# Biases, weights and halves around two feed-forward stages, identity matmuls on TensorE, and another order of double steps

### What is the reference?

```python
x = hidden_states                                    # (16, 1024, 256); 16 heads of 16
x = x + attn_a(layernorm(x))                         # gated relative position bias, out @ Wo.T + bo
x = x + ffn(layernorm(x))
x = x + attn_b(layernorm(x))                         # causal, low-rank q and kv, rope, out @ Wout + bout
x = x + ffn(layernorm(x))

def ffn(lhs, rhs):
    lhs_scale = max(max|lhs| over a token, 1e-12) / 127
    rhs_scale = max(max|rhs| over a column, 1e-12) / 127
    q_lhs = clip(round(lhs / lhs_scale), -127, 127)
    q_rhs = clip(round(rhs / rhs_scale), -127, 127)
    return (q_lhs @ q_rhs) * lhs_scale * rhs_scale
```

### What does the change do?

- Wo and bo (Wout and bout for the tail) are kept in tensors that live for the whole kernel and are loaded in the third turn of the attention ahead. The residual is kept for both items; in C it is loaded in the third turn, and GpSimd adds the bias to it half by half in the fourth to seventh turn. In the middle both residuals are loaded at its start, and the bias is added in four halves.
- In a normalisation VectorE takes the first half, ScalarE the second. Maxima and quotients go half by half; the clamp moves behind the turn: VectorE clamps while it copies the turned operand out of PSUM, in place of ScalarE's copy and of the separate clamp.
- TensorE multiplies the identity (512 columns, bf16) into a bank that nobody reads: 20 times ahead of the first spread of middle and tail, 12 times ahead of the turn of item 0, and in the tail of item 1 too.
- In a double step of A both maxima come behind the scores (before, one came ahead of them), on VectorE and ScalarE likewise.

The diff, cut to its core:

```diff
...
+        self.wo, self.bo, self.wo_in, self.bo_in = keep("wo", [P, KE, E], F32), keep("bo", [P, E], F32), wo_in, bo_in
         self.item = keep("item", [P, KE, N], F32)
...
+class Residual:
...
+    def __init__(self, x, x_in, biased):
+        self.x, self.x_in, self.biased = x, x_in, biased
+
+    def load(self, eng, src, n):
+        eng.dma_start(self.x[:, n], src[n].rearrange("(t p) c -> p t c", p=P)).then_inc(self.x_in[n], 16)
+
+    def add_bias(self, pool, shared, turn, n, half):
+        tokens = slice(half * NT // 2, (half + 1) * NT // 2)
+        pool.wait_ge(shared.bo_in, 16 * turn)
+        pool.wait_ge(self.x_in[n], 16 * turn)
+        pool.tensor_tensor(self.x[:, n, tokens], self.x[:, n, tokens],
+                           shared.bo[:].unsqueeze(1).to_broadcast([P, NT // 2, E]), ALU.add).then_inc(self.biased, 1)


 class Front:
...
                         if n > 0:
                             store_group(sp, *before(b, hg))

+                    if n == 2 and following_residual:
+                        for item in range(B):
+                            following_residual[0].load(sp, following_residual[1], item)
+                    if n == 2:
+                        wo_dram, bo_dram = next_weights
+                        sp.dma_start(shared.wo[:], wo_dram.rearrange("(k p) n -> p k n", p=P)).then_inc(shared.wo_in, 16)
+                        sp.dma_start(shared.bo[:], bo_dram.rearrange("(o n) -> o n", o=1).broadcast_to([P, E])).then_inc(shared.bo_in, 16)
+
                     if not (isinstance(b, int) and b == B - 1 and hg >= HG - 2):
                         b2, h2 = following(*following(b, hg))
                         if (b2, h2) == (B - 1, 0):
...
+                        following_residual[0].add_bias(pool, shared, 2, (n - 3) // 2, (n - 3) % 2)


...
                         maxima = [] if causal else planned(i, b, hg)
-                        for m in maxima[:2]:
+                        for m in maxima[:1]:
...
                                            ACT.Exp).then_inc(s_exp, 1)
...
+                        for m in maxima[1:]:
...
                         maxima = planned(i, b, hg)
-                        if len(maxima) > 1:
+                        if causal and len(maxima) > 1:
...
                             pe.wait_ge(s_ld[coming % SETS], 16 * loads * (coming // SETS + 1 - early_one))
-                        if len(maxima) > 1:
+                        if causal and len(maxima) > 1:
...
                     sp.dma_start(oT[:], o[n].rearrange("(k p) n -> p k n", p=P)).then_inc(o_in, 16)
-                    wait_past(sp, s_x1, 2 * n)
-                    sp.dma_start(x[:], xin[n].rearrange("(t p) c -> p t c", p=P)).then_inc(x_in, 16)
...

-                add_bias(0)
-                for b in range(B - 1):
-                    add_bias(b + 1)
-                    if following:
+                if following:
+                    for b in range(B):
+                        for half in range(2):
+                            residual.add_bias(pool, shared, turn, b, half)
+                    for b in range(B):
                         low_parts(b)
-                if following:
-                    low_parts(B - 1)

             @block.vector
...
-                def normalise(dst, src, w, turn, s_one, s_two, s_three):
+                def normalise(dst, src, w, turn, s_one, s_two, s_moved, s_three):
                     v.wait_ge(s_one, turn + 1)
                     v.reciprocal(rstd[:, w], sd[:, w]).then_inc(s_two, 1)
                     v.wait_ge(s_two, turn + 1)
-                    for t in range(NT):
+                    v.scalar_tensor_tensor(out=shift[:, w], in0=mv[:, w, :, 0], scalar=-1.0, in1=rstd[:, w],
+                                           op0=ALU.mult, op1=ALU.mult).then_inc(s_moved, 1)
+                    for t in halves[0]:
                         i = v.tensor_scalar(dst[:, t, :], src[:, t, :], mv[:, w, t, 0:1], rstd[:, w, t:t + 1],
                                             ALU.subtract, ALU.mult)
                     i.then_inc(s_three, 1)


-                def scale_heads(n):
+                def scale_heads(n, k):
                     if n == 0:
                         v.wait_ge(rest_of.item_in, 32)
                     else:
                         v.wait_ge(o_in, 32 * n)
-                    for k in range(KE):
-                        v.wait_ge(s_spread, KE * n + k + 1)
-                        v.tensor_tensor(oT[:, k, :], oT[:, k, :], ps[:, 2 + k, :], ALU.mult).then_inc(s_on, 1)
+                    v.wait_ge(s_spread, KE * n + k + 1)
+                    v.tensor_tensor(oT[:, k, :], oT[:, k, :], ps[:, 2 + k, :], ALU.mult).then_inc(s_on, 1)

                 def first_residual(n):

-                    v.wait_ge(s_xb, n + 1)
                     for half in range(2):
+                        v.wait_ge(s_xb, 2 * B * (turn - 1) + 2 * n + half + 1)
                         tokens = slice(half * NT // 2, (half + 1) * NT // 2)
                         wait_past(v, s_y, 2 * n + half + 1)
-                        v.tensor_tensor(x1[:, tokens], yp[:, tokens], x[:, tokens], ALU.add).then_inc(s_x1, 1)
+                        v.tensor_tensor(x1[:, tokens], yp[:, tokens], x[:, n, tokens], ALU.add).then_inc(s_x1, 1)
                         wait_past(v, s_x1, 2 * n + half + 1)
                         for t in halves[half]:
                             i = v.bn_stats(st[:, 0, t, :], x1[:, t, :])
...
                 def quotients(n):
-                    v.wait_ge(s_norm, n + 1)
-                    v.tensor_reduce(amax[:], h[:], AX_X, ALU.max, apply_absolute_value=True).then_inc(s_scale, 1)
-                    v.wait_ge(s_scale, 3 * n + 1)
-                    v.tensor_scalar(scale[:], amax[:], 1e-12, 1.0 / QMAX, ALU.max, ALU.mult).then_inc(s_scale, 1)
-                    v.wait_ge(s_scale, 3 * n + 2)
-                    v.reciprocal(inv[:], scale[:]).then_inc(s_scale, 1)
-
-                    v.wait_ge(s_scale, 3 * n + 3)
-
                     wait_past(v, s_yb, 2 * n)
-                    for half in halves:
-                        for t in half:
+                    for half in range(2):
+                        tokens = slice(half * NT // 2, (half + 1) * NT // 2)
+                        v.wait_ge((s_norm, s_norm_b)[half], n + 1)
+                        v.tensor_reduce(amax[:, tokens], h[:, tokens], AX_X, ALU.max,
+                                        apply_absolute_value=True).then_inc(s_scale, 1)
+                        v.wait_ge(s_scale, 6 * n + 3 * half + 1)
+                        v.tensor_scalar(scale[:, tokens], amax[:, tokens], 1e-12, 1.0 / QMAX,
+                                        ALU.max, ALU.mult).then_inc(s_scale, 1)
+                        v.wait_ge(s_scale, 6 * n + 3 * half + 2)
+                        v.reciprocal(inv[:, tokens], scale[:, tokens]).then_inc(s_scale, 1)
+                        v.wait_ge(s_scale, 6 * n + 3 * half + 3)
+                        for t in halves[half]:
                             i = v.tensor_scalar(y[:, t, :], h[:, t, :], inv[:, t:t + 1], ROUND, ALU.mult, ALU.add)
                         i.then_inc(s_q, 1)
-                    for half in range(2):
-                        v.wait_ge(s_q, 2 * n + half + 1)
-                        part = y[:, half * NT // 2:(half + 1) * NT // 2, :]
-                        v.tensor_scalar(part, part, ROUND + QMAX, ROUND - QMAX, ALU.min, ALU.max).then_inc(s_clamp, 1)
+
+
+                def clamp_operand(b, half):
+                    cols = slice(half * BANK, (half + 1) * BANK)
+                    v.wait_ge(s_tb, 2 * b + half + 1)
+                    wait_past(v, s_f, 2 * b)
+                    v.tensor_scalar(yT[:, :, cols], turned_operand(b)[:, half], QMAX, -QMAX, ALU.min, ALU.max).then_inc(s_yT, 1)


...

                 def second_norm(b):
                     statistics(xo, 1, b, s_x2, 2 * (b + 1), s_stats2, s_aggr2)

                     wait_past(v, s_tr, KE * b)
-                    normalise(h2, xo, 1, b, s_sd2, s_rstd2, s_norm2)
-
-                scale_heads(0)
+                    normalise(h2, xo, 1, b, s_sd2, s_rstd2, s_shift2, s_norm2)
+
+                scale_heads(0, 0)
+                scale_heads(0, 1)
                 rest_of.invert(v)
                 first_residual(0)
                 quantised(0)
-                scale_heads(1)
+                clamp_operand(0, 0)
+                scale_heads(1, 0)
+                clamp_operand(0, 1)
+                scale_heads(1, 1)
                 second_residual(0)
                 if following:
                     second_norm(0)
                 v.wait_ge(s_x2, 2)
                 first_residual(1)
                 quantised(1)
+                clamp_operand(1, 0)
+                clamp_operand(1, 1)
                 if following:
                     v.wait_ge(w_in, 16 * n_weights)
                     rotate(0, 0)
...

```

(95 more changed lines are left out.)

### What does the profiler show before the change?

The page is one execution under the profiler, slowest core; times in us unless marked ns, Lnnn a source line. Parts: engine busy times, 40 slices in busy tenths (PEclk is TensorE's granted clock), DMA queues, the critical chain, the costliest instruction groups (busy, mean ns, idle before and its releaser), DMA issues. The chain is left out here.

```text
span 1084.6 us, 19823 instructions; the slowest of 8 cores (1073.9 to 1084.6 us)
## 1 busy us (share of the span) xinstructions
PE 895.3 (83%) x7340; PEld 384.8 (35%) x7340; DVE 770.2 (71%) x1675; ACT 630.7 (58%) x789; POOL 419.1 (39%) x456
## 2 busy tenths in 40 slices
PE   2974789999999999999986376867999999998642
PEld 1551323333333333333322253422444444442331
DVE  4645868787878777787854688458888888881286
ACT  1345668888888888888875022320666665666211
POOL 5236346575666666674574300120111111111210
PEclk9986989999999999999999686656999999998766
DMA  7399792383836362622131410324132312301231
GB/s 158 42 225 214 110 152 56 73 118 81 116 80 86 81 86 72 91 47 49 41 93 27 169 39 30 76 96 81 18 50 51 46 26 33 51 13 56 72 107 44
DMA packets 68021, 85.58 MB, mean 79 GB/s; under 512 B 21539, under 2 KB 40819, under 8 KB 67700
## 3 DMA queue, kind: packets, MB, share of 16 engines
q1 hardware_dynamic: 63684, 79.45, 37.9%
q10 hardware_dynamic: 3744, 4.59, 1.3%
q0 software_dynamic: 496, 0.26, 0.1%
HBM read 61.48 MB, written 21.77 MB: 77 GB/s over the span
## 5 line engine op out<-in xcount | busy, mean ns | idle before, releaser
L1210 POOL TENSOR_TENSOR Anear<-Agates,tabs 128x484 f32<-128x484 f32 (+2 forms) x256 | 240.7, 941 | 166.7 <-DVE Asc L1359 164.0
L1265 ACT ACTIVATE Aprob<-Asc 128x1024 f32<-128x1024 f32 x256 | 260.8, 1019 | 19.1 <-DVE Asc L1359 18.0
L1265 ACT ACTIVATE Cprob<-Csc 128x1024 f32<-128x1024 f32 (+4 forms) x176 | 149.6, 873 | 115.9 <-PE Csc L1415 115.6
L1359 DVE TENSOR_TENSOR Asc<-Asc,Anear 128x484 f32<-128x484 f32 (+2 forms) x256 | 155.8, 609 | 82.7 <-PE Asc L1423 77.7
L1293 DVE TENSOR_REDUCE Cmx<-Cmp 128x1 f32<-128x512 f32 (+3 forms) x276 | 176.2, 662 | 37.1 <-PE Cmp L1514 23.2
L1289 DVE CUSTOM_DVE_ANT_0 Aabove<-Amp,Aabove 128x512 f32<-128x512 f32 x232 | 159.6, 688 | 33.6 <-PE Amp L1476 30.1
L1242 ACT ACTIVATE Aabove<-Amp 128x512 f32<-128x512 f32 x232 | 138.7, 598 | 74.5 <-PE Amp L1457 70.2
L1551 PE MATMUL Aop<-Aprob,values 128*17 128x256 f32 x2048 | 159.7, 385 | 11.1 <-ACT Aprob L1265 10.6
L1184 POOL TENSOR_SCALAR_AFFINE_SELECT Cprob<-Cprob 128x512 f32<-128x512 f32 x64 | 40.6, 634 | 242.4 <-ACT Cprob L1265 242.3
L1433 PE MATMUL Amp<-tabsb,item 128*128 128x242 bf16 (+2 forms) x464 | 102.1, 263 | 25.4 <-POOL item L1190 14.0
L1423 PE MATMUL Asc<-AQA,AKA 99*128 99x512 bf16 (+9 forms) x440 | 97.4, 325 | 1.8 <-ACT Aprob L1265 1.5
(11 more groups left out here) (249 smaller groups left out, 1258.8 us busy)
## 6 DMA issues: line engine op xcount, KB each, us to landing
Agates<-gate SPq DMA_DIRECT2D x16, 1024.0 KB, 7.5
AQA<-q SPq DMA_DIRECT2D x35, 128.0 KB
o<-group_out SPq DMA_DIRECT2D x64, 64.0 KB, 2.1
item<-o SPq DMA_DIRECT2D x4, 1024.0 KB, 6.6
tabs<-skew SPq DMA_DIRECT2D x32, 121.0 KB, 8.6
AKA<-k SPq DMA_DIRECT2D x30, 128.0 KB
CQA<-q SPq DMA_DIRECT2D x30, 128.0 KB
q<-parts SPq DMA_DIRECT2D x4, 768.0 KB, 10.1
```

Source lines behind the costliest of these rows:

```text
L1210: pool.tensor_tensor(near[:, u % 2, 0:hi - lo], gates[:, g, lo:hi], tabs[:, hg * G + g, place], ALU.mult).then_inc(s_prod, 1)
L1265: act.activation(prob[:, j % 2, heads[0]:heads[-1] + 1, lo:], score_view(u, heads, lo), ACT.Exp).then_inc(s_exp, 1)
L1359: vec.tensor_tensor(sc[:, u % 2, lo:hi], sc[:, u % 2, lo:hi], near[:, u % 2, 0:hi - lo], ALU.add).then_inc(s_near, 1)
```

### How fast was the old version?

| | us |
|---|---|
| median of 3 runs | 1088.29 (1086.65 to 1088.52) |
| the profiled execution, its own time | 1086.38 |
| its span on the slowest core | 1084.6 (cores 1073.9 to 1084.6) |
| busy: TensorE, VectorE, ScalarE, GpSimd | 895.3, 770.2, 630.7, 419.1 |

### What was expected?

The prediction took engines waiting on one another in middle and tail, about 260 us, as what the change acts on. Tail 11 us, middle 6 us and A 2 us summed to 19 us saved: 1069 us, range 1059 to 1078.

### Faster or slower?

New time over old: 0.9958, so close to no change.

The changed kernel took 1084.1 us in the median of 8 runs (1080.65 to 1085.51), the kernel before 1088.84 us beside it. The ratio is 0.9958, with a 95% interval of 0.994 to 0.9976: faster by 0.4%, about a quarter of what was forecast. (Some executions of any kernel fall into a slower state; the medians here are over all executions, the ratios and their intervals leave those out, so a ratio is not the quotient of two medians.) The profiled execution's own time was 1084.73 us, its span 1083.0 us on core 5, the slowest.

The account below looks back on a forecast made before the run.

Parts of the forecast that it names:

- the start of the tail: Tail up to the first residual: with weight and bias ready and 20 identity matmuls ahead, it moves up by only 2 us.
- the second normalisations: Middle: the two second normalisations were each to gain 1.3 us.
- Price of the identity matmuls: Ahead of the first spread: 20 cost about 5 us, taken from four 512-column matmuls in 1.02 us at a good clock.
- The tail's item 0: Tail: no scale stall (4.12 us) or clamp (1.29), half the normalisation (1.3), part of the hand-over, against 2 of copies: 6 us.
- Item 1: Tail, second item: saves about 3.5 us.
- The middle's item 0: Middle: 1 us gained up to the first residual, as the bias still follows the residual's load; then feed-forward gains 5 us.
- The clamps ahead of the rotation: Middle: item 1's clamps stand behind TensorE's 6.17 us of factors and ahead of VectorE's rotation, giving 2 to 3 us back.
- The double steps: A, 16 of 256 steps: TensorE is busy 193 of 200 us, so only waits can return, 2 us in all.
- C hides the residual's load and the additions: C: the 2 MB residual and GpSimd's additions should hide.
- about 260 us for middle and tail: Middle and tail: the span the change acts on, in which engines wait on one another.

### Why was the prediction wrong?

Forecast was 1069 us (1059 to 1078), 19 us faster; measured was 1084.1 us, 4 to 5 us faster. The shortfall of 14 us is spread over six terms of the sum. The largest, 4 us, is a term put at nothing, TensorE's clock late in the middle; the others, each about 2 us, are the start of the tail, item 0 in tail and middle, the second normalisations and A.

**The main cause of the measured outcome.** The 20 identity matmuls ahead of the first spread of middle and tail. Beside one another on one chip the kernel before took 1090.01 us, the changed kernel 1084.84 us, and the changed kernel without those 20 matmuls 1076.96 us: all the rest of the change together (early weights and biases, halves, the clamp's new place, the 12 identity matmuls ahead of the turns) brings 13 us, and the 20 matmuls give 7.9 us of it back; in the mean of the cores, by the stages of these profiles, it is 2.9 us in the middle and 3.6 us in the tail. They last 4.5 to 6.2 us, and in the tail nothing else is waited for ahead of the first spread, since the same change took the loads of weight and bias out of the way. How the 13 us divide among the other parts was not run.

**Price of the identity matmuls: right; what was left to pay it: wrong.** About 5 us for 20 was forecast, and they took 4.48 us at the full clock and 6.16 us where 0.72 of it was granted in the mean. Forecast for the tail was that, with weight and bias ready, the first residual would still move up by 2 us: 7 us of room, less 5 us for the 20. It stayed (12.7 us into the stage before, 12.9 and 11.9 us after in two executions, means of the cores). The step that failed is that room. With the 20 left out the first residual came 9.4 us into the tail, so the room was 3.3 us, and the 20 took 2.5 to 3.5 us of it.

Two readings made the room too large. One is that the slowest core was taken for the stage: there the projection waited 4.74 us for the weight, and the residual came after 14.4 us. On six of the eight cores the projection waited for VectorE's scaling before the change already, and it started 3.8 us into the stage in the mean, not 6.1 us as on the slowest core. On all eight the wait of the residual that ended last was that for GpSimd's addition of the bias, as the forecast had it; but the first half of the projection, which the residual needs too, was done 9.6 us into the stage in the mean, so that taking the bias away could win about 3 us. The other is the projection itself: a residual 7 us earlier on the slowest core would have come some 4 us behind the earliest start of the projection, and without the 20 it came 6.1 us behind it. The timeline of the kernel before on core 5, with the stage's start at 1010.24, shows a projection that does not wait for the weight and a residual that waits for GpSimd:

```profile
1010.28 1.02 PE L2082 MATMUL Tps<-rows,iselb 48*128 48x512 bf16 x4 [1.40 <-PEq L1064]
1013.47 8.52 PE L2091 MATMUL Tps<-Two,item 128*128 128x256 f32 x32 [2.17 <-DVE item L1842]
1023.66 1.23 DVE L1850 TENSOR_TENSOR Tx<-Tps,Tx 128x1024 f32<-128x1024 f32 x1 [9.13 <-POOL Tx L1789]
```

**The tail's item 0, forecast 6 us, brought 3.7 us** (from first residual to scaled product 23.1 us before, 19.4 us after). The stall of the scale behind GpSimd was taken at 4.12 us, the slowest core's; over the eight cores it was 0.17 to 4.12 us, 2.8 us in the mean. And the 12 identity matmuls ahead of item 0's turn, for which the forecast took nothing off, cost 1.4 us there: with the 20 left out it was 19.9 us, with all identity matmuls left out 18.5 us. Item 1, forecast 3.5 us, brought 4.2 us (26.1 to 21.9 us from its first residual to the end of its second).

**The middle's item 0, forecast 1 and 5 us, brought 0.9 and 3.0 us**; the kernel without the 20 had its scaled product at 30.3 us, 6.7 us ahead of before, so the 20 cost 2.3 to 2.8 us here, by the two executions of the changed kernel.

**The second normalisations, forecast 1.3 us each, brought 0.3 us each** (12.1 to 11.8 us from the product to the turn): ScalarE's four tiles take 2.07 us where VectorE's four take 1.38 us, so the split ends with ScalarE, little ahead of the 2.67 us of all eight on VectorE.

**The clamps ahead of the rotation, forecast to give back 2 to 3 us, gave back 2.5 us.** That step was right.

**Put at nothing: TensorE's clock later in the middle.** The forecast had no term for it, and it cost 4 us. From item 1's product to the middle's end the kernel took 62.1 us before and 65.8 us after (65.0 us in a second execution), though its work there differs only in one normalisation by halves. TensorE waited 11.3 to 11.6 us ahead of the turn of item 1's second normalisation (8.8 to 9.3 us before, over the eight cores). On the slowest core it was then granted 0.50 (1.2 GHz) up to 100 us into the stage, and the key factors, the matmuls for item 0's rotated keys, went from 4.2 to 7.1 us in the mean of the cores. Eighteen identity matmuls put into that wait brought the stretch down to 61.2 us and the middle from 139.0 to 134.3 us, with VectorE's order left alone. The cores show it by themselves too: seven of the changed kernel were granted 0.55 to 0.56 over the stretch and took 66.1 to 66.7 us, the eighth was granted 0.61 and took 61.3 us. So the clock is shown to be the cause of that loss. Why it falls there more often after the change than before is not shown; without any identity matmul the stretch took 64.7 us (about 62 us on three cores, about 66 us on five), so they are not needed for it.

**The double steps, forecast 2 us in all, brought nothing:** a middle turn of A took 57.82 us and then 57.75 us. That C hides the residual's load and the additions was right (284.2 and 284.1 us).

By terms, in us, forecast against measured: start of the tail 2 and 0, its item 0 6 and 3.7, its item 1 3.5 and 4.2, the middle up to item 0's product 6 and 3.9, its second normalisations 2.6 and 0.6, clamps -2.5 and -2.5, the clock later 0 and -4, A 2 and 0. These measured terms add up to about 6 us; front and A were 1.5 us longer in that execution, which is within what the front alone scatters from core to core (129.8 to 135.9 us). The forecast spoke of about 260 us for middle and tail; they were 137 and 71 us before, 208 us, and no term rests on that.

### What carries over to other kernels?

Matmuls that only keep TensorE running are free in a wait (behind 18 of them in a wait of 11.5 us the next turn came 85.1 us into the stage, and 85.2 us without them) and cost more than half of their length on the chain; so look for the wait in the kernel as it will be, not as it was, and put them where the wait remains (here late in the middle, not at a stage's start whose loads the same change moved away). A kernel with the 18 late in the middle and without the 20 was not run. Before a wait of one core is put into a sum, look whether the other cores have it: here the slowest core waited 4.7 us for a load that six of eight did not wait for. And look at what else the same step needs: the other wait (here the projection) sets how much the removal of the last one can bring. When work is split in halves over two engines, the price is that of the slower engine's half.

### What did the runs show of the hardware?

- The same 20 matmuls of 512 columns took 4.48 us where TensorE was granted its full clock (1.00) and 6.16 us where it was granted 0.72 in the mean; 12 took 5.26 us at 0.52. At the full clock that is 0.22 us for one, at about half 0.44 us. The Trainium skill's "TensorE: Matmul & The Clock Gate", Part 1, gives 215.7 and 426.7 ns for back-to-back matmuls of 512 columns at 2.4 and 1.2 GHz; the trace agrees.
- A VectorE cast of 0.18 us on 32 columns lasted up to 2.3 us beside a GpSimd addition and ended with it; the same happened to an instruction with two SBUF inputs (0.19 us elsewhere, 2.2 to 2.3 us) and to the scale of eight columns (0.17 us beside no addition, up to 4.12 us in the tail and 4.43 us in the middle). The reciprocal ahead of them kept its 0.35 us, on four cores of the changed kernel in the middle of an addition. All eight cores met the stall in the middle, and taking it away did not shorten the stage (139.1 against 139.0 us).
- Among the eight cores of one execution the tail took 68.9 to 73.6 us before the change and 62.2 to 64.5 us after it. Two things that the cores met differently before, the late weight (two cores) and the stall behind GpSimd (0.17 to 4.12 us), went with the change; that they are the whole of the difference is not shown.
